# Decoder group kernel: scores on two 64-row tiles, time-step operations on GpSimd, projections one step later, and edits in the recurrence's tail

## The edit

- The mask and `k_exp` are 8 heads wide in place of 16, so one masked key tile serves the partitions 0 to 63 (heads 0 to 7) and 64 to 127 (heads 8 to 15). A score matmul contracts over 64 partitions, on the upper or lower half of the array, and the steps take the quads in the order 0, 2, 1, 3, so that two neighbours lie on different halves. They are issued two together, every second step, into four score banks in place of three.
- `O_R` and `O_PROJ` lose their second buffer and lie in one bank with `O_PV`.
- GpSimd takes the sums and products of the time step (`delta`, `delta_x`) from VectorE, between the masks of the sequences 4 to 7. It runs an unrolled loop over the groups.
- The projections stand one step later.
- In the recurrence, extra clock-keeping matmuls stand in states 4, 7 and after the last, GpSimd may start the first mask of x0 earlier, and the last part's output, rounded to half precision, is copied back to PSUM by ScalarE before VectorE adds it.

```diff
-CONST_W = dict(ident=(128, 128), head_mask=(128, HEADS), rank=(128, EXPERTS), ones=(128, 128))
+CONST_W = dict(ident=(128, 128), head_mask=(128, 2 * HQ), rank=(128, EXPERTS), ones=(128, 128))
-NS, NP, NT = 3, 4, 2
+NS, NP, NT = 4, 4, 2
+QUAD_OF = (0, 2, 1, 3)
-        k_exp = [sb(f"k_exp{i}", [128, HEADS, LEN]) for i in range(2)]
+        k_exp = [sb(f"k_exp{i}", [128, 2 * HQ, LEN]) for i in range(2)]
-        S = [ps[:, i, :] for i in (4, 5, 0)]
+        S = [ps[:, i, :] for i in (4, 5, 0, 3)]
-        O = [ps[:, 2, :], ps[:, 3, :]]
-        O_PV, O_R, O_PROJ = ([o[:, i * 128:(i + 1) * 128] for o in O] for i in (0, 1, 3))
+        O = [ps[:, 2, i * 128:(i + 1) * 128] for i in range(4)]
+        O_PV, O_R, O_PROJ = O[0:2], O[2], O[3]
-        PART_BC, DELTA, DELTA_X = (2, 6, 10, 14), (18, 22), (26, 30)
+        PART_BC = (2, 6, 10, 14)
+        DELTAS = {4: (0, 0), 5: (0, 1), 6: (1, 0), 7: (1, 1)}
+        AWAKE = {STATE: 2}, {4: 1, 7: 1}
-            i, r = divmod(k - 2, QUADS)
+            i, r = divmod(k - 3, QUADS)
+                        if n in AWAKE[j]:
+                            keep_clock(MS, AWAKE[j][n])
-                    nc.tensor.matmul(S[k % NS][:, 0:HQ * keys], q_T[:, s * LEN:(s + 1) * LEN],
-                                     k_exp[s % 2][:, q * HQ:(q + 1) * HQ, 0:keys],
-                                     start=True, stop=True).then_inc(at[a, "s"], 1)
+                    nc.tensor.matmul(S[k % NS][:, 0:HQ * keys], q_T[top:top + 64, s * LEN:(s + 1) * LEN],
+                                     k_exp[s % 2][top:top + 64, masked, 0:keys], start=True, stop=True,
+                                     tile_position=(top, 0)).then_inc(at[a, "s"], 1)
-                for k in range(NS - 1):
+                for k in range(PAIR):
                     scores(k)
-                    if k + NS - 1 < steps:
-                        scores(k + NS - 1)
+                    if k % PAIR == 0 and k + PAIR < steps:
+                        for ahead in range(PAIR):
+                            scores(k + PAIR + ahead)
                 nc.scalar.copy(out_f16[:, :, :], tiles(FOUT)).then_inc(q_added, 1)
+                act.wait_ge(q_added, g + 1)
+                nc.scalar.copy(tiles(FOUT), out_f16[:, :, :]).then_inc(q_back, 1)
-                dve.wait_ge(q_added, g + 1)
-                link(nc.vector.tensor_tensor(res[:, :, :], out_f16[:, :, :], xs[5][:, :, :], ALU.add))
+                dve.wait_ge(q_back, g + 1)
+                nc.vector.tensor_tensor(res[:, :, :], tiles(FOUT), xs[5][:, :, :], ALU.add).then_inc(q_sum, 1)
+            def delta(g, j):
+                pool.wait_ge(m_pos, g * 2 + j + 1)
+                pool.wait_ge(m_log, g * 2 + j + 1)
+                nc.gpsimd.tensor_tensor(dt[:, j, :], dt[:, j, :], sp[:, j, :], ALU.add).then_inc(m_dt, 1)
-                    for half in range(int(i == 0 and a == "s1"), 2):
-                        nc.gpsimd.tensor_tensor(*masked_k(s, half, 2, ATTN[a]["keys"]), ALU.mult).then_inc(at[a, "km"], 1)
+                    nc.gpsimd.tensor_tensor(*masked_k(s, 0, 1, ATTN[a]["keys"]), ALU.mult).then_inc(at[a, "km"], 1)
+                    if following is not None and i in DELTAS:
+                        work, j = DELTAS[i]
+                        (delta, delta_x)[work](following, j)
```

More of the change, by code:

```diff
@@ L78 @@
 STEPS = SG * QUADS
-FRONT_LINKS, DVE_LINKS = 18, 126
+FRONT_LINKS, DVE_LINKS = 17, 124
 def build(nc, x_tok_d, x_pad_d, ctx_d, mamba_d, conv_d, rest_d, const_d, sel_d, out_d):
@@ L214, in masked_k @@
         def masked_k(s, part, parts, keys):
-            shape, heads = [128, HEADS // parts, keys], slice(part * HEADS // parts, (part + 1) * HEADS // parts)
+            shape, heads = [128, 2 * HQ // parts, keys], slice(part * 2 * HQ // parts, (part + 1) * 2 * HQ // parts)
             return (k_exp[s % 2][:, heads, 0:keys], k_T[:, s, 0:keys].unsqueeze(1).to_broadcast(shape),
@@ L243, in build @@
         for a in ATTN:
-            for n in ("qkv", "q", "k", "v", "km0", "km", "s", "m", "e", "t", "pt", "o", "rt", "rp", "rT", "oT", "op", "r"):
+            for n in ("qkv", "q", "k", "v", "km", "s", "m", "e", "t", "pt", "o", "rt", "rp", "rT", "oT", "op", "r"):
                 at[a, n] = sem(f"{a}_{n}")
+        at["s1", "km0"] = sem("s1_km0")
         at["x0", "xb"], at["s1", "xb"] = sem("x0_xb"), sem("s1_xb")
@@ L251, in build @@
         q_turn = sem("q_turn")
+        m_last, q_back, q_sum = sem("m_last"), sem("q_back"), sem("q_sum")
         q_added, q_scaled = sem("q_added"), sem("q_scaled")
@@ L266, in build @@
         SOFTPLUS_EXP, SOFTPLUS_LOG = (4, 8), (12, 16)
-        PART_BC, DELTA, DELTA_X = (2, 6, 10, 14), (18, 22), (26, 30)
+        PART_BC = (2, 6, 10, 14)
+        DELTAS = {4: (0, 0), 5: (0, 1), 6: (1, 0), 7: (1, 1)}
         F_HIDDEN, F_RELU, F_OUT, F_ADD, F_SEED, F_NORM = (1, 3, 5, 7), (2, 4, 6, 8), 9, 10, 13, 13
         FIRST_KV = 13
+        AWAKE = {STATE: 2}, {4: 1, 7: 1}
         TAIL_CLOCK = {2: 1, 3: 2}
-        VALUES, RECIP, TURN_R, SCALE, PROJECT_O, ADD, SEED, NORM, TURN_X, NEXT = 4, 4, 5, 5, 6, 7, 8, 8, 9, 10
+        VALUES, RECIP, TURN_R, SCALE, PROJECT_O, ADD, SEED, NORM, TURN_X, NEXT = 4, 4, 5, 5, 6, 7, 8, 8, 9, 11
         B_ROWS = (0, 1, 4, 7)
@@ L298, in to_project, with km_count @@
             return i + SG if i is not None and i + SG < SG * len(chain) else None
-        def km_count(chain, g, i, half):
-            first = int(i < SG and chain[0] != "x0")
-            return g * (2 * SG - first) + 2 * (i % SG) + half + 1 - first
+        def km_count(chain, g, i):
+            first = int(i < SG and chain[0] == "s1")
+            return g * (SG - first) + i % SG + 1 - first
         def pair_count(g, p):
@@ L493, in mamba @@
                         else:
-                            pe.wait_ge(q_added, before + 1)
+                            pe.wait_ge(q_sum, before + 1)
                         keys_and_values("x0", g, 0).then_inc(kv0, 1)
@@ L529, in scores @@
                 def scores(k):
-                    i, q = divmod(k, QUADS)
+                    i, r = divmod(k, QUADS)
                     a, s = chain[i // SG], i % SG
                     keys = ATTN[a]["keys"]
-                    if q == 0:
+                    if r == 0:
                         after_seq(pe, chain, g, "q", i)
[L535 to L538, removed]
+                    if i == 0 and a == "s1":
+                        pe.wait_ge(at[a, "km0"], g * PAIR + r // PAIR + 1)
+                    elif r == 0:
+                        pe.wait_ge(at[a, "km"], km_count(chain, g, i))
+                    top, masked = 64 * (QUAD_OF[r] // 2), slice(r // PAIR * HQ, (r // PAIR + 1) * HQ)
                     if k >= NS:
                         after_step(pe, chain, g, "e", k - NS)
-                    elif k >= 1 and following is not None and chain != ["x0"]:
+                    elif 1 <= k <= HALVES and following is not None and chain != ["x0"]:
                         pe.wait_ge(m_abs, following * 2 + k)
-                    nc.tensor.matmul(S[k % NS][:, 0:HQ * keys], q_T[:, s * LEN:(s + 1) * LEN],
-                                     k_exp[s % 2][:, q * HQ:(q + 1) * HQ, 0:keys],
-                                     start=True, stop=True).then_inc(at[a, "s"], 1)
+                    nc.tensor.matmul(S[k % NS][:, 0:HQ * keys], q_T[top:top + 64, s * LEN:(s + 1) * LEN],
+                                     k_exp[s % 2][top:top + 64, masked, 0:keys], start=True, stop=True,
+                                     tile_position=(top, 0)).then_inc(at[a, "s"], 1)
                 def transposes(k):
@@ L563, in values @@
                     if i >= 2:
-                        after_seq(pe, chain, g, "r", i - 2)
+                        after_seq(pe, chain, g, "oT", i - 2)
                     for h_ in range(HQ):
@@ L567, in values @@
                             mm = nc.tensor.matmul(O_PV[i % 2][32 * q:32 * q + 32, :], v_head[0:keys, s, q, h_, :],
-                                                  prob_T[q][0:keys, h_, :], start=(h_ == 0), stop=(h_ == HQ - 1),
+                                                  prob_T[QUAD_OF.index(q)][0:keys, h_, :], start=(h_ == 0), stop=(h_ == HQ - 1),
                                                   tile_position=(0, 32 * q))
@@ L573, in transpose_r @@
                     after_seq(pe, chain, g, "rt", i)
-                    nc.tensor.transpose(O_R[i % 2], r_tok[i % 2][:, :, :].rearrange("p h d -> p (h d)"),
+                    if i >= 1:
+                        after_seq(pe, chain, g, "rT", i - 1)
+                    nc.tensor.transpose(O_R, r_tok[i % 2][:, :, :].rearrange("p h d -> p (h d)"),
                                         ident).then_inc(at[chain[i // SG], "rp"], 1)
@@ L579, in out_proj @@
                     after_seq(pe, chain, g, "oT", i)
-                    nc.tensor.matmul(O_PROJ[i % 2], o_T[i % 2][:, :], W(f"{a}_wo"),
+                    if i >= 1:
```

(53 more changed lines are left out.)

## The computation

```python
# recurrence (d_inner 256, 16 states)
dt = softplus(einsum('bld,ed->ble', dt_low, W_dt) + b_dt)
h = exp(dt_t[..., None] * A) * h + dt_t[..., None] * B_t[:, None, :] * x_t[..., None]
y = einsum('bdn,bn->bd', h, C_t)
# attention
scores = einsum('bhqd,bhkd->bhqk', qh, kh) * scale
attn = softmax(scores, axis=-1)
out = einsum('bhqk,bhkd->bhqd', attn, vh)
# last part: out rounded to half precision before the residual
out = float_quantize(einsum('bsh,dh->bsd', hq, wq) + bq, 5, 10)
```

## Baseline

| | |
|---|---|
| time, median of 3 runs | 887.76 us (885.96 to 888.36) |
| the profiled execution: time, span | 885.75 us, 883.9 us |
| busy, share of the span: TensorE (PE) | 771.1 us, 87% |
| VectorE (DVE) | 703.1 us, 80% |
| ScalarE (ACT) | 523.6 us, 59% |
| GpSimd (POOL) | 415.2 us, 47% |
| chain of waits: PE, DVE, ACT, issue, POOL | 47%, 30%, 12%, 8%, 3% |
| mean granted TensorE clock | 0.96 |

### Profiler output for the unedited kernel

The page is one execution under the profiler, slowest core; times in us unless marked ns, Lnnn a source line. Parts: engine busy times, 40 slices in busy tenths (PEclk is TensorE's granted clock), DMA queues, the critical chain, the costliest instruction groups (busy, mean ns, idle before and its releaser), DMA issues.

```text
span 883.9 us, 14756 instructions
## 1 busy us (share of the span) xinstructions
PE 771.1 (87%) x4374; PEld 416.6 (47%) x4374; DVE 703.1 (80%) x1666; ACT 523.6 (59%) x2216; POOL 415.2 (47%) x295
## 2 busy tenths in 40 slices
PE   5778999999879799999888799999978789789974
PEld 2223555466424355556523355646633345556641
DVE  0798785799999776689999967679999978568861
ACT  2543575699643295499844366579854439238852
POOL 2497513544297341364268551445349653245400
PEclk9699999999999999999999999999999999899995
DMA  5431000002031100000223100000213100000000
GB/s 226 107 96 52 13 1 1 4 1 75 10 104 57 36 1 2 3 1 2 79 65 90 37 13 1 1 4 1 79 35 95 44 7 2 1 1 1 1 2 13
DMA packets 14524, 30.16 MB, mean 34 GB/s; under 512 B 1776, under 2 KB 2160, under 8 KB 14320
## 3 DMA queue, kind: packets, MB, share of 16 engines
q1 hardware_dynamic: 14448, 29.24, 11.4%
HBM read 27.92 MB, written 1.31 MB: 33 GB/s over the span
## 4 chain that ended last, share of the span: by engine, by line
PE 47%; DVE 30%; ACT 12%; issue 8%; POOL 3%; DVEq 0%; ACTq 0%; POOLq 0%
PE ps L543 11%; DVE h L1073 9%; PE ps L554 7%; ACT prob L848 5%; PE ps L567 5%; PE ps L638 4%; PE ps L464 3%; DVE d_bx L1062 3%; PE ps L380 3%; PE ps L664 2%; DVE prob_T L1153 2%; ACT ps L768 2%; POOL hc L1344 2%; DVE n_max L1145 2%; PE ps L434 2%
## 5 line engine op out<-in xcount | busy, mean ns | idle before, releaser
L848 ACT ACTIVATE prob<-ps,n_max 128x120 f32<-128x120 f32 (+1 forms) x768 | 268.2, 389 | 11.0 <-DVE n_max L1145 11.0
L1359 POOL TENSOR_TENSOR k_exp<-k_T,const_w 128x960 f32<-128x960 f32 (+1 forms) x92 | 167.0, 1837 | 170.4 <-ACT k_T L796 67.8
L543 PE MATMUL ps<-k_exp,q_T 128*128 128x480 f32 (+1 forms) x384 | 192.0, 585 | 0.7 <-DVE k_exp L1139 0.6
L1344 POOL TENSOR_TENSOR hc<-h,c_s 128x512 f32<-128x512 f32 x124 | 154.3, 1270 | 58.1 <-DVE h L1073 58.1
L848 ACT ACTIVATION_READ_ACCUMULATOR prob<-ps,n_max 128x1 f32 x768 | 179.4, 234 | 0.0
L1145 DVE TENSOR_REDUCE n_max<-ps 128x4 f32<-128x480 f32 (+1 forms) x192 | 127.7, 665 | 39.2 <-PE ps L543 36.8
L464 PE MATMUL ps<-hc,const_w 128*128 128x512 f32 x248 | 135.2, 660 | 25.2 <-POOL hc L1344 23.8
L1073 DVE TENSOR_TENSOR_SCAN h<-ps,d_bx 128x512 f32<-128x512 f32 x128 | 151.2, 1209 | 0.0
L554 PEld LDWEIGHTS ps<-const_w,prob 128*120 128x120 f32 (+1 forms) x768 | 87.6, 138 | 119.0 <-ACT prob L848 82.4
L1153 DVE COPY prob_T<-ps 120x512 f32<-120x512 f32 (+1 forms) x192 | 130.7, 681 | 11.5 <-PE ps L554 7.7
L768 ACT ACTIVATE ps<-dt,neg_a 128x508 f32<-128x508 f32 x128 | 86.5, 685 | 86.0 <-DVE h L1073 85.3
(11 more groups left out here) (151 smaller groups left out, 1024.6 us busy)
## 6 DMA issues: line engine op xcount, KB each, us to landing
c_s<-bc_rows SPq DMA_DIRECT2D x64, 256.0 KB, 3.3
b_s<-bc_rows SPq DMA_DIRECT2D x16, 256.0 KB, 4.5
rest_w<-rest_w_dram SPq DMA_DIRECT2D x1, 2761.0 KB, 11.3
x_pad<-x_pad_dram SPq DMA_DIRECT2D x4, 262.0 KB, 3.2
x<-x_tok_dram SPq DMA_DIRECT2D x4, 256.0 KB, 2.7
out_dram<-x SPq DMA_DIRECT2D x4, 256.0 KB, 2.0
mamba_w<-mamba_w_dram SPq DMA_DIRECT2D x1, 818.0 KB, 4.3
u<-conv_rep_dram SPq DMA_DIRECT2D x1, 512.0 KB, 5.4
```

The lines of the kernel that those rows point to most:

```text
L543: nc.tensor.matmul(S[k % NS][:, 0:HQ * keys], q_T[:, s * LEN:(s + 1) * LEN], k_exp[s % 2][:, q * HQ:(q + 1) * HQ, 0:keys], start=True, sto ...
L848: ex = nc.scalar.activation(prob[k % NP][:, h_, 0:keys], S[k % NS][:, h_ * keys:(h_ + 1) * keys], ACT.Exp, bias=n_max[k % NP][:, h_:h_ + 1 ...
L1344: nc.gpsimd.tensor_tensor(hc[i % (2 * NM)][:, :], h[n % NM][:, j, :], c_s[n % NCS][:, :], ALU.mult).then_inc(m_hc, 1)
L1359: nc.gpsimd.tensor_tensor(*masked_k(s, half, 2, ATTN[a]["keys"]), ALU.mult).then_inc(at[a, "km"], 1)
```

## Expected

TensorE was taken to bind the attention, VectorE and ScalarE close behind, with ScalarE the floor once it is relieved. Attention 28 us less and recurrence 4 less made 32, rounded for small stalls to 857 us, range 842 to 876.

## On the chip

Change in run time: +1.4%.

The changed kernel takes 899.66 us, median of 4 runs (891.87 to 903.63), against 887.11 us for the kernel before on the same chip; the ratio is 1.0135 with a 95% interval of 1.0105 to 1.0165. It is slower, by about 12 us. The profiled execution was the fastest of the four, 891.87 us with a span of 889.7 us, so its trace explains only 5.8 us. The four mean granted TensorE clocks were 0.965, 0.954, 0.949 and 0.945, in the order of rising time: the other three runs took 7 to 12 us more than the first, at a lower clock.

What follows compares the result with a forecast made beforehand.

Steps and rivals of the forecast that it cites:

- the 28 us forecast for the attention stages: Attention: 4 us less in s1 with x1 and about 3 in x0, 7 us in each of four groups.
- TensorE binds, so its relief shortens the stage by 4 us: Stage of s1 and x1: TensorE relieved, ScalarE the floor at 58.45 us, some 2 us of waits, 60.5 in all.
- The overlap: Score matmuls: two row tiles run at once, four drop from 4 to about 2 us, TensorE to about 6 in 7.81.
- The way to 895 us: Attention: 64-row matmuls don't overlap, pairs delay transposes 1 us every second step, single output banks add waits; slower 0.07.
- VectorE loses four operations: Stage of s1 and x1: four 128x512 operations of about 0.69 us leave VectorE, which falls to about 57 us.
- The shorter mask shortens x0's start by 3 us: x0: the mask, 1.84 us twice per sequence, is written once, shortening the ramp by about 3 us.
- The recurrence's tail: Recurrence: last part's addition takes 0.7 us from PSUM, about 7 us less in four groups, 4 net of the copy.
- the copy back: Recurrence: ScalarE's copy back, on the way to the addition, takes some 3 us of the gain again.
- The clock-keeping matmuls: Recurrence: the extra matmuls should fit into TensorE's idle time.

Runs made afterwards that it cites:

- the scores' part alone: Kernel before with only 64-row score tiles, pairs, half masks, four score banks and single output banks: 896.02 us, ratio 1.0101.
- with the recurrence's tail besides: Changed kernel with the time-step operations back on VectorE and the projections one step earlier, as before: 890.58 us, ratio 1.0036.

## Looking back

### Why the prediction was wrong

The forecast was 857 us, 30 less than before; the kernel took 899.66 against 887.11 us, ratio 1.0135.

**The main cause.** TensorE got its relief and the attention did not get shorter. The score matmuls' busy time fell from 192.0 to 106.5 us, but a sequence of the attention takes 7.74 to 7.80 us with the scores' part of the change, where it took 7.81. What holds it then is no full engine but a chain of dependent work that goes once round TensorE, ScalarE and VectorE in 7.74 us, with each of them busy for 6.7 to 6.8. So the 28 us forecast for the attention stages did not come, and the change's costs were left: the time-step operations on GpSimd, 3.0 us in each of three stages at full clock, and a lower TensorE clock in three of the four runs (0.945 to 0.954). With the scores' part alone the kernel took 896.02 us, 10.0 more than before, at mean granted clocks of 0.924 to 0.943 in place of 0.950 to 0.960.

**"TensorE binds, so its relief shortens the stage by 4 us" failed.** The overlap was forecast rightly. Its size per sequence was less than forecast, TensorE busy for 7.0 us instead of 6: on the chain the four scores had taken 3.43 us, not 4, and the four transposes of a step take 0.58 to 0.66 us where they took 0.44 to 0.56. The larger error was the floor. I took the next engine's busy time plus 2 us of waits for a whole stage as reachable, 60.5 us. At full clock the stage of the two attentions took 64.16 us with the pairs and 64.45 before, measured between the same two instructions. VectorE, busy for 7.50 of 7.81 us before, is not the floor either: in the last group it has less to do, 6.65 us per sequence, and the sequence still takes 7.74 to 7.77. That the ring sets this time is read from the chain and from this comparison. In the changed kernel the ring goes through the layer norm, and there a link was lengthened: with one operation of it 0.8 us longer the sequence went from 7.74 to 8.53 us. No run shortened a link. The way to 895 us that I named as the strongest against me is not what happened either: the 64-row matmuls do overlap, and at full clock pairs, masks and single output banks together change a stretch by less than 0.5 us.

**The clock was left out.** The forecast had TensorE slower or faster only by its work. With the scores' part alone its clock fell to 1.2 GHz nine times at the starts and ends of attention stages, once before the change; ahead of one such fall TensorE had been busy for 7.78 of 10 us, in the same place before the change for 8.63, without a fall. The same stage takes 64.16 us without a fall, 65.23 with one and 66.38 with two. The runs spread with the clock: with the scores alone 891.1 us at 0.943 and 898.0 at 0.924, and with the recurrence's tail besides 884.67 at 0.957 and 894.59 at 0.940. With the score matmuls issued singly on the same 64-row tiles three of four runs were back at 0.955 to 0.962. That the falls cost time is shown, and that the pairs bring more of them; that they are the whole of the 10 us is not. The pairs are not the only cause either: with the time-step operations alone the clock was 0.942 to 0.962.

**"VectorE loses four operations" failed.** They left its stream, but on GpSimd each held a VectorE operation until it ended: in the changed kernel twelve small operations took 1.04 or 1.33 us where they take 0.22 or 0.35, about 11 us in all, against some 8 us that the twelve moved operations had cost there. Moved alone, in the kernel before, they cost 19.6 us (905.57 against 886.0), or 12.5 in the run whose clock was as before. Put back in the changed kernel they gave 3.2 us by medians, within the noise of the two, but that kernel's clocks were lower; at a clock of 0.949 in both the difference is 8 us, and one stage at full clock fell from 67.27 to 64.28 us. The forecast also counted the stage's gain in four groups, and the operations stand in three. Why they went with a higher clock in the changed kernel and with a lower one in the kernel before stays open.

**The projections a step later** were given no cost. With the time step on VectorE in both, going back to the earlier step took the kernel from 896.49 to 890.58 us. They moved a mask over the copy that spreads the reciprocals, which then took 0.84 to 1.07 us in place of 0.22 eight times, 5.7 us; but at full clock the stage takes 64.28 us with them late and 64.16 with them early, so this is not where the 5.9 us went. A part goes with the clock, and the rest stays open.

**"The shorter mask shortens x0's start by 3 us" failed.** From x0's first row maximum to its first layer norm it was 17.6 us before and 17.8 after. The masks were not what the start waited for: before, in the third group, both masks of the first sequence had ended at 510.5, and the first row maximum began at 515.3. GpSimd only idled longer.

**The recurrence's tail was right and under-sized.** The last part's addition takes 0.69 us instead of 2.50, 4.07 and 2.51 in the three woven places, and the copy back, charged with 3 us, let VectorE wait for 0.43 us in each. That gives 2.0 us in each of three recurrences, 6.0, forecast 4. The traces show 8.0 us less for the four recurrences; the rest is in the main a clock fall at the end of the second group's recurrence that only the trace of before has. The clock-keeping matmuls cost nothing that shows: ahead of the addition no scan starts later than before. With the tail the kernel took 890.58 us, the scores alone 896.02; the runs of the two overlap, and a part of it goes with the clock (0.940 to 0.957 against 0.924 to 0.943).

Laid in a row, the medians are 886.0 (before), 896.0 (scores), 890.6 (with the tail), 896.5 (with late projections), 899.7 (with the time step on GpSimd), or as ratios to the kernel before beside each 1.0101, 1.0036, 1.0125 and 1.0135. The first step stands clear of the noise, the next two nearly so; the last does not by medians, and rests on the traces and on the run of that part alone.

### What to carry to other kernels

When three engines are busy for over 90% of a stage, relief of the one that the chain names buys only the distance to the next limit, and that need not be an engine: a ring of dependent work through all of them can be as long as the full engine was. Follow the chain through one period, in a stretch where the other engines have less to do, before the gain is forecast. An operation moved to GpSimd is not gone from VectorE: look which VectorE operations will run beside it. In these traces operations of the layer norm and a copy within SBUF lasted until GpSimd was done. An engine that is given idle time may lose clock, so compare the mean granted clock of every run before a small difference is read, and compare stages in which the clock did not fall.

### What the runs showed of the hardware

A VectorE operation on 128x1 elements took 1.04 us in place of 0.13 to 0.22, and ended within 0.01 us of a GpSimd operation of 1.28 us. A score matmul of 480 columns in float32 cost 0.81 us behind work of the same tile height and 1.00 us behind full-height work, while two on different halves took about 1.0 us together. One fall of the TensorE clock to 1.2 GHz cost 1.8 us at the end of a recurrence and 1.1 us at the end of an attention stage. And a kernel with less TensorE work ran at a mean granted clock of 0.924 to 0.943, where the kernel before held 0.947 to 0.962 in the 17 runs beside the experiments.
